# Two small roundings moved from VectorE to GpSimd, a memset in eight pieces, and new instruction orders

### What does this kernel compute?

```python
xn = layernorm(x)                                  # x: 1 x 2048 x 256, bf16
q = rope(xn @ Wq + bq); k = rope(xn @ Wk + bk); v = xn @ Wv + bv   # 16 heads, 4 key heads, 16 wide
attn = where(causal, q k^T * scale, min)
p = softmax(attn.astype(float32)).astype(bf16)
x = x + (p @ v) @ Wo
# mixture: 8 experts of 176, the best 2 of each token, and a gated shared expert of 704
x = x + sum over the best 2 of w * ((silu(xn @ w_gate[e]) * (xn @ w_up[e])) @ w_down[e]) \
      + sigmoid(xn @ shared_gate_w) * ((silu(xn @ sw_gate) * (xn @ sw_up)) @ sw_down)
```

### What was edited?

GpSimd now makes the two rounded parts of the negated maxima (`negate`, a step of its own order), behind VectorE's `fold`. `negc` has two buffers in place of one. The memset of the second half of `k_z` is cut into eight, along the tokens. The order strings of all five engines are written anew; the letter `n` is new in GpSimd's. On VectorE `fold` follows a block's last maximum, as `negate` did. Of the order strings, the start and the end of VectorE's, and the start of GpSimd's are shown.

```diff
@@ -49,6 +49,7 @@
 AHEAD = 1
 NEG_ROW = D
 KINDS = 3
+ZERO_PIECES = 8
 K_ROT, Q_ROT = 0, 1
 ROUTE_PARTS = 6
 
...
@@ -141,59 +142,59 @@
-        "m": "mark", "f": "final_pool"},
+        "m": "mark", "f": "final_pool", "n": "negate"},
...
-        "aanhaxharhrvhlnnrxsmmshmmhmrmmxnvrlxrmmrmmrmsmmvmlmrsmsmmmrmmrmvmlrmmsmmsmsmmmbsmmmsmmmsmmmmsmmsmmmsmmsm"
...
-        "myyyyyymyzmzyzyzyyyyzzf",
+        "aanaxahrhhrhvnlnxrmsmsmnxrmrmhvmlmrmmhrmrmsmmvxmlmmsrsmmmmrmmrmmvmlmmrsmmsmmbmmsmmsmmmmsmmmmsmmsmmmmsmsm"
...
+        "ymyyyyyyyyzmyzzzyyyyzzf",
...
-        "hlhlhlhlhlhlhhlhlhlhlhlclhhmlhillchihlihlilhlhhllhcchlhlihlhlhlilicchcctthiltttthtilitthlthtittilchtcltc"
...
+        "hhllhlnhlhlhhlhllhlhhllhnhlihlihlhlhilmichlhlclhhllcchhllhhlhilnhcclilciichtltthiitiitthlttlttihiiilhtlh"
...
@@ -253,6 +254,7 @@
         "load_group": ("sp", [("load_group", g) for g in range(1, KV_HEADS)]),
         "score": ("pe", maxima), "turn_max": ("pe", [("turn_max", b) for b in blocks]),
         "escore": ("pe", probs), "values": ("pe", values),
+        "negate": ("pool", [("negate", b) for b in blocks]),
         "causal": ("pool", [("causal", b, j) for b in blocks for j in range(key_tiles(b)) if on_diagonal(b, j)]),
         "turn_out": ("pe", [("turn_out", b) for b in blocks]),
         "exp": ("act", [("exp", *s[1:]) for s in probs]), "out": ("act", [("out", b) for b in blocks]),
@@ -288,7 +290,7 @@
                 emptied += 1
                 steps.append(step)
                 if step[0] == "max" and step == last_max(step[1]):
-                    steps.append(("negate", step[1]))
+                    steps.append(("fold", step[1]))
                 continue
             step = next(left[LETTERS[engine][letter]])
             steps.append(step)
@@ -351,7 +353,7 @@
         qte = sb("qte", [P, QTE_RING, BLK], BF16)
         cmat = sb("cmat", [P, QTE_RING, TPB, P], BF16)
         mx = sb("mx", [P, TPB, GROUP, NB], F32)
-        negc = sb("negc", [P, TPB, GROUP], F32)
+        negc = sb("negc", [P, 2, TPB, GROUP], F32)
         prob = sb("prob", [P, P_RING, BLK], BF16)
         o_sb = sb("o_sb", [P, BLK], F32)
         o_rec = sb("o_rec", [P, TPB, GROUP], F32)
@@ -476,7 +478,7 @@
         s_scatter = sem("s_scatter")
         st_q = [sem(f"st_q{n}") for n in range(HALF)]
         m_full, m_free = sem("m_full"), sem("m_free")
-        c_ready = sem("c_ready")
+        s_fold, c_high, c_ready = sem("s_fold"), sem("c_high"), sem("c_ready")
         e_full, e_exp = sem("e_full"), sem("e_exp")
         causal_ok, pv_done, o_copied, rec_ok = sem("causal_ok"), sem("pv_done"), sem("o_copied"), sem("rec_ok")
         s_load_e, s_load_x = [sem(f"s_load_e{n}") for n in range(2)], [sem(f"s_load_x{n}") for n in range(2)]
@@ -598,7 +600,7 @@
                     sp.dma_start(scr_s.rearrange("(p r) c -> p (r c)", p=P),
                                  a["blank"].rearrange("(p r) c -> p (r c)", p=P)).then_inc(s_fill, 16)
                 if step[0] == "ones":
-                    sp.wait_ge(s_zero, 3)
+                    sp.wait_ge(s_zero, 2 + ZERO_PIECES)
                     for h in range(GROUP):
                         sp.dma_start(k_z[ROW * h + NEG_ROW:ROW * h + NEG_ROW + 2, 1, h, :], a["ones"])\
                             .then_inc(s_ones[1], 16)
@@ -676,20 +678,26 @@
                     after(pool, {"low": lo_ok, "hidden": h_ok, "causal": causal_ok}[step[0]], step)
                 if step[0] == "low_e":
                     after(pool, s_low_e, step)
+                if step[0] == "negate":
+                    after(pool, c_ready, step)
                 if step[0] == "mark":
                     pool.wait_ge(s_mark, step[1] + 1)
                 if step[0] == "final":
                     pool.wait_ge(s_final_pool, finals.index(step) + 1)
 
             finals = [s for s in steps if s[0] == "final" and not by_vector(s)]
-            computing = [s for s in steps if s[0] in ("low", "hidden", "causal", "low_e", "mark") or s in finals]
+            computing = [s for s in steps if s[0] in ("low", "hidden", "causal", "low_e", "mark", "negate")
+                         or s in finals]
             before_low = {s: computing[n - 1] for n, s in enumerate(computing) if s[0] == "low"}
             nc.gpsimd.memset(q_st[:, :, :].rearrange("p h t -> p (h t)").bitcast(F32), 0.0).then_inc(s_zero, 1)
             nc.gpsimd.memset(cmat[:, :, :, :].rearrange("p n t c -> p (n t c)").bitcast(F32), 0.0).then_inc(s_zero, 1)
             nc.gpsimd.memset(v_all[:, :, :, :], 0.0).then_inc(s_vone, 1)
             pool.wait_ge(s_vone, 1)
             nc.gpsimd.memset(v_all[:, :, :, D:D + 1], 1.0).then_inc(s_vone, 1)
-            nc.gpsimd.memset(k_z[:, 1, :, :].rearrange("p h t -> p (h t)").bitcast(F32), 0.0).then_inc(s_zero, 1)
+
+            for n in range(ZERO_PIECES):
+                cols = slice(n * T // ZERO_PIECES, (n + 1) * T // ZERO_PIECES)
+                nc.gpsimd.memset(k_z[:, 1, :, cols].bitcast(F32), 0.0).then_inc(s_zero, 1)
 
             for step in steps:
                 if step[0] == "low_e":
@@ -698,6 +706,18 @@
                     cols = slice(n * E_ALL // E_PARTS, (n + 1) * E_ALL // E_PARTS)
                     nc.gpsimd.tensor_tensor(we[e % 2][:, 1, cols], raw_e[:, cols], we[e % 2][:, 0, cols].bitcast(F32),
                                             ALU.subtract).then_inc(s_low_e, 1)
+                if step[0] == "negate":
+                    b = step[1]
+                    after(pool, s_fold, ("fold", b))
+                    if b >= QTE_RING:
+                        pool.wait_ge(m_free, m_no[("join", b - QTE_RING)] + 1)
+                    if b == 0:
+                        pool.wait_ge(s_zero, 2)
+                    rows = cmat[:, b % QTE_RING, :, :].rearrange("p t (h r) -> p t h r", h=GROUP)
+                    nc.gpsimd.tensor_copy(rows[:, :, :, NEG_ROW], negc[:, b % 2, :, :]).then_inc(c_high, 1)
+                    pool.wait_ge(c_high, b + 1)
+                    nc.gpsimd.tensor_tensor(rows[:, :, :, NEG_ROW + 1], negc[:, b % 2, :, :],
+                                            rows[:, :, :, NEG_ROW], ALU.subtract).then_inc(c_ready, 1)
                 if step[0] == "mark":
                     s = step[1]
                     if s == 0:
@@ -1062,18 +1082,14 @@
                     dve.wait_ge(m_full, slot + 1)
                     nc.vector.tensor_reduce(mx[:, i % TPB, h, kb:kb + 1], ps_m[:, slot % M_BANKS, 0:width(i, kb)],
                                             AX.X, ALU.max).then_inc(m_free, 1)
-                if step[0] == "negate":
+                if step[0] == "fold":
                     b = step[1]
                     last_unit = ("max", b, TPB * (BLOCKS[b][1] + 1) - 1, BLOCKS[b][1], GROUP - 1)
                     dve.wait_ge(m_free, m_no[last_unit] + 1)
-                    if b == 0:
-                        dve.wait_ge(s_zero, 2)
-                    link(nc.vector.tensor_reduce(negc[:, :, :], mx[:, :, :, 0:BLOCKS[b][1] + 1], AX.X, ALU.max,
-                                                 negate=True))
-                    rows = cmat[:, b % QTE_RING, :, :].rearrange("p t (h r) -> p t h r", h=GROUP)
-                    link(nc.vector.tensor_copy(rows[:, :, :, NEG_ROW], negc[:, :, :]))
-                    nc.vector.tensor_tensor(rows[:, :, :, NEG_ROW + 1], negc[:, :, :],
-                                            rows[:, :, :, NEG_ROW], ALU.subtract).then_inc(c_ready, 1)
+                    if b >= 2:
+                        after(dve, c_ready, ("negate", b - 2))
+                    nc.vector.tensor_reduce(negc[:, b % 2, :, :], mx[:, :, :, 0:BLOCKS[b][1] + 1], AX.X, ALU.max,
+                                            negate=True).then_inc(s_fold, 1)
                 if step[0] == "join":
                     b = step[1]
                     g, qb = BLOCKS[b]
@@ -1228,7 +1244,7 @@
                             for n in range(qb + 1):
                                 pe.wait_ge(s_direct[n], 16 * 2 * GROUP)
                         if g == 1 and b == FIRST_OF[g]:
-                            pe.wait_ge(s_zero, 3)
+                            pe.wait_ge(s_zero, 2 + ZERO_PIECES)
                             pe.wait_ge(s_ones[1], 16 * GROUP)
                         if g and b == FIRST_OF[g]:
                             loads = (g + 1) // HALF if g % HALF else g // HALF
```

More of the change, by code:

```diff
@@ L149 @@
     "pe":
[L150 to L164, removed]
@@ L165 @@
-        "reoevesetsesedesseresevedseresesesesegeuessevegesuesestseevseeggeuuedenesederereveeseedsesvsrdrsotslsese"
-        "swwsesggueeusstegusgsusdeesreevesedeesseeressevseeedeesesdrreseseevseeseseeseveeeeenesseeeeveseeseseeees"
-        "veseseeseesseeveesseeseeseveseeeeeeeeneveeeeeeeeveeoeeeleeeveeowwvlowwlww",
-    "dve":
-        "aanhaxharhrvhlnnrxsmmshmmhmrmmxnvrlxrmmrmmrmsmmvmlmrsmsmmmrmmrmvmlrmmsmmsmsmmmbsmmmsmmmsmmmmsmmsmmmsmmsm"
[L170 to L176, removed]
-        "myyyyyymyzmzyzyzyyyyzzf",
@@ L178 @@
-    "act":
```

(50 more changed lines are left out.)

### Where does the old version spend its time?

The page is one execution under the profiler, slowest core; times in us unless marked ns, Lnnn a source line. Parts: engine busy times, 40 slices in busy tenths (PEclk is TensorE's granted clock), DMA queues, the critical chain, the costliest instruction groups (busy, mean ns, idle before and its releaser), DMA issues.

```text
span 574.3 us, 11897 instructions
## 1 busy us (share of the span) xinstructions
PE 519.0 (90%) x3738; PEld 319.3 (56%) x3738; DVE 497.7 (87%) x1044; ACT 468.6 (82%) x1082; POOL 297.8 (52%) x380
## 2 busy tenths in 40 slices
PE   0779999989999989899899999999999999989961
PEld 0446888754455545556566566566555655654340
DVE  8989999988999999999799999889989877556984
ACT  4876665878689888898888889999989999889971
POOL 5022576458496787615254565463545734754253
PEclk9889999999999999999999999999999999999987
DMA  8401204605042453660335551853337256423723
GB/s 256 134 25 42 78 3 137 254 1 171 14 162 91 152 202 113 195 210 1 121 110 175 193 190 52 247 138 120 135 125 238 98 150 232 142 99 103 255 74 111
DMA packets 36286, 76.79 MB, mean 134 GB/s; under 512 B 11392, under 2 KB 25728, under 8 KB 32080
## 3 DMA queue, kind: packets, MB, share of 16 engines
q1 hardware_dynamic: 32992, 67.89, 36.4%
q0 software_dynamic: 3232, 8.15, 4.1%
HBM read 53.45 MB, written 25.07 MB: 137 GB/s over the span
## 4 chain that ended last, share of the span: by engine, by line
PE 69%; DVE 15%; issue 5%; DMA 4%; ACT 4%; SPq 1%; POOL 0%; POOLq 0%; ACTq 0%; DVEq 0%
PE ps_m L1237 20%; PE ps_e L1259 16%; PE ps_gu L1314 11%; PE ps_d L1334 9%; DVE mx L1063 5%; PE ps_o L1277 5%; DMA goes_to<-scr_s 4%; ACT prob L825 2%; PE ps_m L1240 2%; DVE y_all L1124 2%; PE ps_m L1286 1%; PE ps_gu L1259 1%; DVE stats L928 1%; PE ps_gu L1294 1%; DVE cmat L1075 1%
## 5 line engine op out<-in xcount | busy, mean ns | idle before, releaser
L1063 DVE TENSOR_REDUCE mx<-ps_m 128x1 f32<-128x512 f32 (+3 forms) x640 | 363.4, 605 | 45.1 <-PE ps_m L1240 19.1
L825 ACT ACTIVATE prob<-ps_e 128x512 bf16<-128x512 f32 (+3 forms) x592 | 298.2, 546 | 40.2 <-PE ps_e L1259 34.4
L1237 PE MATMUL ps_m<-k_z,q_st 128*128 128x512 bf16 (+3 forms) x640 | 220.3, 353 | 4.4 <-DVE qte L1086 1.5
L1259 PE MATMUL ps_e<-qte,k_z 128*128 128x512 bf16 (+3 forms) x592 | 199.8, 352 | 2.4 <-ACT prob L825 1.7
L734 POOL TENSOR_TENSOR work<-u_sb,work 128x256 f32<-128x256 f32 x94 | 68.6, 731 | 107.7 <-DVE work L1112 105.7
L1237 PEld LDWEIGHTS ps_m<-k_z,q_st 128*128 128x128 bf16 x640 | 61.7, 97 | 76.7 <-DVE mx L1063 52.7
L1259 PEld LDWEIGHTS ps_e<-qte,k_z 128*128 128x128 bf16 x592 | 56.2, 97 | 60.0 <-ACT prob L825 37.4
L747 POOL TENSOR_TENSOR h_lo<-work,h_hi 128x256 fp32r<-128x256 f32 x63 | 46.0, 730 | 55.1 <-ACT h_hi L861 54.7
L1314 PE MATMUL ps_gu<-x_r,ws_gu 128*128 128x256 f32 x352 | 67.1, 316 | 1.1 <-DVE owner L1058 0.7
L724 POOL TENSOR_SCALAR_AFFINE_SELECT prob<-prob 128x512 bf16<-128x512 bf16 x64 | 41.3, 649 | 46.9 <-ACT prob L825 45.0
L1314 PEld LDWEIGHTS ps_gu<-x_r,ws_gu 128*128 128x128 f32 x352 | 52.5, 195 | 5.9 <-issue 2.5
(11 more groups left out here) (139 smaller groups left out, 615.9 us busy)
## 6 DMA issues: line engine op xcount, KB each, us to landing
we<-scr_w SPq DMA_DIRECT2D x23, 1280.0 KB, 5.8
scr_w<-we SPq DMA_DIRECT2D x8, 1280.0 KB, 6.5
land<-in_wex SPq DMA_DIRECT2D x8, 640.0 KB, 4.9
scr_s<-in_blank SPq DMA_DIRECT2D x1, 2967.0 KB, 12.4
land<-scr_s SPq DMA_DIRECT2D x23, 128.0 KB, 5.0
ws_gu<-scr_y SPq DMA_DIRECT2D x10, 256.0 KB, 5.6
x_in<-in_x SPq DMA_DIRECT2D x8, 256.0 KB, 3.7
out<-y_all SPq DMA_DIRECT2D x8, 256.0 KB, 2.2
```

What stands on the lines that cost most here:

```text
L825: nc.scalar.activation(prob[:, n % P_RING, off:], e_bank(step)[:, off:], ACT.Exp, scale=SCALE).then_inc(e_exp, 1)
L1063: nc.vector.tensor_reduce(mx[:, i % TPB, h, kb:kb + 1], ps_m[:, slot % M_BANKS, 0:width(i, kb)], AX.X, ALU.max).then_inc(m_free, 1)
L1237: mm = pe.matmul(bank, q_st[:, g % HALF, i * P:(i + 1) * P], k_z[:, g % HALF, h, kb * BLK:kb * BLK + w], start=True, stop=kb < qb)
L1259: mm = pe.matmul(e_bank(step)[:, off:], k_z[:, BLOCKS[b][0] % HALF, h, j * P:(j + 1) * P], qte[:, b % QTE_RING, off:], start=True, stop=True)
```

### How long did it take before?

| | us |
|---|---|
| median of 3 runs | 576.52 (576.24 to 578.5) |
| the profiled execution | 576.1, span 574.3 |
| TensorE busy | 519.0 (90% of the span) |
| VectorE busy | 497.7 (87%) |
| ScalarE busy | 468.6 (82%) |
| GpSimd busy | 297.8 (52%) |
| VectorE's reductions of scores (640) | 363.4, 605 ns each |
| GpSimd's 94 products of 128x256 | 68.6, 731 ns each |
| GpSimd's memset of half of `k_z` (128x4096 f32) | 3.7, at 5.4 us |

### Faster or slower?

Run time went down by 1.6%.

The changed kernel takes 567.44 us (median of 4, 565.87 to 568.74) against 576.51 us (576.24 to 578.5) of the kernel before: 9.1 us less, a ratio of 0.9835 (95% interval 0.9812 to 0.9859). The forecast was 573.0 us. The profiled execution took 566.9 us, with a span of 565.2.

A forecast was written before the change was run, and what follows sets the result against it. The prediction took TensorE to bound the kernel, VectorE and ScalarE close behind. It summed -5 us for VectorE's relief, 0.5 lost in the last block and 1 in other hand-overs to -3.5 us: 573.0 us, range 566.5 to 578.5.

The forecast's parts named there:

- may move this by some us either way: All engines' order strings: writing them anew was given no term in the sum, only a spread of some us.
- TensorE bounds the kernel with VectorE close behind: Between 50 and 543 us: TensorE holds the kernel; in 200 to 300 us it is busy 94.4 of 100, VectorE 91.9.
- The relief of VectorE: End of the 16 blocks: two small operations leave VectorE, freeing 10.1 us, about half credited, so -5 us.
- two outliers: Two long instances of the small operations, 1.6 and 1.95 us, adding about 3.1 us to the 7.0 at medians.
- The price of the hand-over: VectorE to GpSimd in every block: last block loses about 0.5 us, hand-overs elsewhere give back 1 us.
- The memset in eight pieces: Memset of the second half of `k_z`: its split was said to move no work off the path.

### Why was the prediction right in its direction and wrong in its size?

**The main cause is the new orders, which the forecast counted as nothing.** With the new orders alone and the rounding still on VectorE the kernel took 568.45 us against 577.09, 8.6 us less; with the rounding on GpSimd alone and the old orders it took 575.11, 2.0 us less; the whole change gives 9.1. The step that failed is the sentence that the order written anew "may move this by some us either way": a term of the sum was put at zero with a spread, and it was nearly the whole result. The range of 566.5 to 578.5 held the 567.44 us, barely, and by no term of the sum: that it did is luck.

**That TensorE bounds the kernel with VectorE close behind was right, and it was read too loosely.** Between 200 and 300 us TensorE was busy for 94.4 of 100 us, and the 5.6 us in which it was idle there are what a better order can win. With the change it is busy for 99.6. At equal amounts of TensorE work the changed kernel is level at 103 us, 7.7 us ahead at 297 us, and 8.0 us ahead at 533. With the new orders up to 300 us and the old ones behind, the kernel took 570.72 us against 576.53: the front half alone keeps 5.8 us.

**Most of the waits were there to be read before the change.** TensorE had waited 3.8 us for loads of routed tokens, 3.7 us for the rounded maxima and 3.1 us for divisions. Moving four loads one place up in SyncE's queue won 4.2 us: those waits went and none for the weights came. Moving one block's division, for which TensorE had waited 2.67 us, three sums up on VectorE won 1.2 us: that wait fell to 0.21, and one of 2.26 came for the next block's division. Together with the move of the rounding they took the kernel from 577.14 to 570.07 us, with the old orders for all else. The new orders do not win in just this way: they end the loads' wait, but bring 4.9 us of waits for experts' weights (3.9 in the changed kernel), and they win 2.4 us more between 103 and 155 us, where the routing is done.

**The relief of VectorE was mis-sized at both ends.** The forecast took medians and two outliers, 10.1 us; the means in the trace, 345 and 432 ns, give 16 x 0.777 = 12.4 us. But it then credited half, 5 us, to the time. With both operations left out on every engine and the old orders the kernel won 3.8 us, and that is the ceiling for those orders. It was made wholly between 201 and 272 us, where the two outliers had held TensorE for 1.71 and 1.59 us. So what counted was the two blocks in which the pair was held, and not VectorE's load; TensorE's direct waits in the two other blocks where it waited were 0.2 us each. The operation that stayed on VectorE, the fold, took 0.18 to 0.22 us in all 16 blocks: of the three, the change moved the two that can be held.

**The price of the hand-over was about right.** The forecast took 1.5 us; with the move alone the kernel is 1.8 us slower than with the rounding left out, a difference of two medians that is itself uncertain by about as much. In 13 of the 16 blocks of the changed kernel the rounded maxima are ready 0.85 to 0.90 us after the fold began, against about 0.70 in most blocks before. With the move alone TensorE waits 6 times for them, 2.2 us in all; in the changed kernel once, 1.2 us, in the last block. There the maxima are ready 1.29 us after the fold began, 0.68 before, which is 0.6 us more where the forecast took 0.5; GpSimd's two operations take 0.44 and 0.52 us there in place of 0.25 and 0.27, beside sums that VectorE makes at the same time.

**Move and orders are not two gains to be added.** 2.0 and 8.6 would be 10.6, the change gives 9.1. The new orders shorten the held pair by themselves, from at most 1.62 and 1.95 us to 0.73 and 0.62, with less of GpSimd's work beside it at those moments. The single measurements are uncertain by 2 us or so, so the overlap rests on the traces more than on this sum, and that the move adds anything once the orders are new is not shown.

**The memset in eight pieces does nothing to the time that can be seen**, as forecast: in one piece the kernel took 566.16 us. The pieces follow one another so closely that VectorE's waiting cast is held until the last of them ends.

**What stays open.** Which engine's order carries the gain was not tried, and what the new orders win in the routing stage (2.4 us between 103 and 155 us) was not isolated: the one edit tried there, a block's addition of its maxima to the queries placed ahead of a routing step on VectorE, lost 2.6 us. The traces show where VectorE was held, not what else would free it.

### What carries over to other kernels?

When a change rewrites an order, the order is a term of the sum: list the waits of the bounding engine in the trace before, one by one with their times, and try the longer ones by moving one step each. They are an upper estimate and not a sum to be credited: of the three kinds tried here, the loads gave their whole wait, the division gave 1.2 of 2.67 us because the next wait took its place, and the third edit lost 2.6 us. Price an operation by what TensorE waited behind it and not by its share of a full engine, and look at its longest instances: the mean above the median says that something holds it. Before moving small work from VectorE to GpSimd, look at what GpSimd does at those moments; moving GpSimd's work away may be worth as much.

### What did the runs show of the hardware?

VectorE's copies, casts and operations with two inputs between SBUF tiles can be held by GpSimd's operations, however small they are themselves. In the kernel before, the timeline at the outlier of 1.95 us, an operation over 16 elements:

```profile
212.77 0.40 DVE L1074 CAST cmat<-negc 128x16 bf16<-128x16 f32 x1
...
213.06 0.73 POOL L734 TENSOR_TENSOR work<-u_sb,work 128x256 f32<-128x256 f32 x1
213.20 1.95 DVE L1075 TENSOR_TENSOR cmat<-negc,cmat 128x16 bf16<-128x16 f32 x1
...
213.74 0.63 POOL L724 TENSOR_SCALAR_AFFINE_SELECT prob<-prob 128x512 bf16<-128x512 bf16 x1
...
214.34 0.72 POOL L747 TENSOR_TENSOR h_lo<-work,h_hi 128x256 fp32r<-128x256 f32 x1
...
215.21 0.40 PE L1247 MATMUL ps_m<-ident,cmat 128*128 128x128 bf16 x4 [1.71 <-DVE cmat L1075]
```

Three operations of GpSimd run back to back until 215.06, VectorE's ends at 215.15, and TensorE, which had waited 1.71 us, goes on at 215.21. The same in the routing step of the kernel before, first VectorE and then GpSimd:

```profile
120.27 0.68 DVE L1033 CAST ends<-ends_i 128x8 f32<-128x8 int32 x1
120.98 0.79 DVE L1034 COPY ends<-ends 128x8 f32<-128x8 f32 x1
...
121.93 0.59 DVE L1037 COPY ends<-ends 128x2 f32<-128x2 f32 x1
...
122.62 0.74 DVE L1037 COPY ends<-ends 128x4 f32<-128x4 f32 x1
```

```profile
120.19 0.73 POOL L747 TENSOR_TENSOR h_lo<-work,h_hi 128x256 fp32r<-128x256 f32 x1 [2.58 <-ACT h_hi L861]
120.87 0.87 POOL L699 TENSOR_TENSOR we<-land,we 128x320 fp32r<-128x320 f32 x1
121.74 0.75 POOL L747 TENSOR_TENSOR h_lo<-work,h_hi 128x256 fp32r<-128x256 f32 x1
122.45 0.88 POOL L699 TENSOR_TENSOR we<-land,we 128x320 fp32r<-128x320 f32 x1
```

GpSimd's operations end at 120.92, 121.74, 122.49 and 123.33; VectorE's copies of 2 to 8 elements end at 120.95, 121.77, 122.52 and 123.36, each 0.03 us later. In the changed kernel the same copies, with GpSimd idle beside the first two:

```profile
120.61 0.17 DVE L1053 CAST ends<-ends_i 128x8 f32<-128x8 int32 x1
120.81 0.17 DVE L1054 COPY ends<-ends 128x8 f32<-128x8 f32 x1
...
121.42 0.59 DVE L1057 COPY ends<-ends 128x4 f32<-128x4 f32 x1
```

They take 0.17 us, and the one that is long stands beside GpSimd's operation of 121.35 to 121.99. The whole step went from 4.5 us (119.66 to 124.14) to 2.5 us (120.00 to 122.48).

Not every operation of VectorE is held. The fold (`negc`, a reduction between SBUF tiles) took 0.22 us for 128x64 elements in the kernel before whether GpSimd was busy or idle, and 9 of its 16 instances ran beside an operation of GpSimd. Of the 448 reductions of a whole bank of `ps_m`, 253 began while GpSimd was busy; they took 0.681 us at the median and the others 0.682.

At the start of the kernel a cast of 128x4 elements, 0.17 us at other times, stands beside GpSimd's memset, in the kernel before and then in the changed kernel:

```profile
5.40 3.70 POOL L692 MEMSET k_z<- 128x4096 f32 x1
6.95 2.18 DVE L933 CAST mean_b<-mv 128x4 bf16<-128x4 f32 x1
```

```profile
5.40 3.97 POOL L700 MEMSET k_z<- 128x512 f32 x8
6.95 2.45 DVE L953 CAST mean_b<-mv 128x4 bf16<-128x4 f32 x1
```

The cast ends 0.03 us behind the memset in both. Cutting the memset into eight pieces of about 0.5 us did not let it in between two of them.

The Trainium skill, "SBUF — State Buffer", section "SBUF: two separate sides", says that VectorE and GpSimd share one pair of ports under an exclusive lock, that whichever starts first holds it for a whole instruction while the other fully blocks, and that of VectorE's operations this concerns those in a two-port mode and those with two inputs in SBUF, the latter only against an operation of GpSimd that reads SBUF. The trace agrees, by the ends that fall 0.03 us behind GpSimd's and by the fold, which has one input and is not held; which mode an operation ran in stands in no trace here. The trace adds that a loser can lose more than once: the subtraction above had begun at 213.20 us and was still held when GpSimd's next operations began at 213.74 and 214.34, for 1.95 us in place of 0.23, and the cast was held over piece after piece of the memset.
